# Triangular inverse on compact 32x32 blocks, and token statistics laid out with features on the partitions, in a gated delta-rule layer

## The chip, the cores and the metric

One Trainium2 chip, eight NeuronCores in two dies of four; the program runs on all eight at once. Cores share no work while it runs: each takes one quarter (512 tokens) of one of two sequences, and recomputes what it needs of the tokens before. The metric is the device time in microseconds of the slowest core. "PE" is TensorE, "DVE" VectorE, "ACT" ScalarE, "POOL" GpSimd, "SP" SyncE.

## What is computed

A feed-forward step, an attention-like layer and a second feed-forward step, in float32. The middle layer is the one that matters here. Sixteen heads, width 128 per head:

```python
q, k, v = short_conv(x @ Wq.T), short_conv(x @ Wk.T), short_conv(x @ Wv.T)   # 4 taps, silu
v_hat = einsum('bthk,vk->bthv', k, Wsv);  e = v_hat - v
s_l2 = sqrt(sum(e * e, -1) + 1e-6);  s_l1 = sum(abs(e), -1)
s_cos = 1 - sum(v_hat * v, -1) / (sqrt(sum(v_hat**2, -1) + 1e-6) * sqrt(sum(v**2, -1) + 1e-6) + 1e-6)
beta = sigmoid(mlp_b(s));  amp = mlp_a(s)               # s = [s_l2, s_l1, s_cos], 32 hidden units
g = -exp(A_log) * softplus(k / norm(k) * amp + dt_bias)
def step(S, q, k, v, g, b):                             # q, k normalised; over 2048 tokens
    S = S * exp(g)[..., None]
    delta = (v - einsum('bhk,bhkv->bhv', k, S)) * b
    S = S + k[..., None] * delta[..., None, :]
    return S, einsum('bhk,bhkv->bhv', q * scale, S)
```

Then the output is normalised per head, gated and projected by `Wo`.

## The kernel before

**Tiles and stages.** The tokens of a core are four tiles of 512 (`TT`), each four chunks of 128 (`NU`). The last tile is the core's own; only it needs queries and outputs. A head's work on a tile is cut into six stages: project, mix, scores, inverse, chunks, finish. The program runs in slots: slot `j` does the project stage of tile `j`, mix of tile `j-1`, scores of `j-2`, inverse of `j-3`, chunks of `j-4` and finish of `j-5` (for the own tile only). Sixteen heads of four tiles are 64 slots, written as one body of 16 and a loop of three more, with 5 slots of tail. What comes before and after (constants, first feed-forward, second feed-forward) is about a tenth of the time.

**The order.** Nothing is scheduled by a tool: in each slot every engine has a list of calls written out by hand (`for j in range(slots): ...` for POOL, PE, ACT and DVE), each engine runs its list in order, and semaphores, one for each kind of result, join them. A call that waits holds everything behind it on its engine. PE's two `wide` banks of PSUM are shared by eleven users in turn (`claim` waits for the reader of the bank's last content).

**Scores.** For seven levels, `products(j, l)` (PE, L795) makes the products of keys (and queries, in the own tile) between the left and right halves of blocks of 2, 4, ..., 128 tokens, for `l` below 5 as 16 matmuls of 32 output rows; `pick(j, l)` (DVE, L1402) copies those under a mask into a full 128x128 matrix per chunk, `lq`; `scale_up(j, l)` (DVE, L1421, L1424, L1426) multiplies decays into the keys for the next level.

**Inverse.** The unit triangular matrix of each chunk is inverted in seven levels in `N` (128 x 512). At each level PE makes `level_x` (L811, 16 matmuls, into `bt`), ACT copies it to `xl` (`take_x`, L1131), PE makes `correct` (L826, 16 matmuls), DVE copies that under the mask into `N` (`invert`, L1441), PE transposes all four chunks (`turn_t`, L837, four 128x128 transposes) and ACT copies half of the result to `T` (`take_t`, L1138) for the next level. POOL resets `N` to the identity (L615).

**Chunks.** Four times in a slot: `read_state` (PE, L865), `right_side` (DVE, L1453), `solve` (PE, L877), `take_w` (ACT, L1154), `write_state` (PE, L886), `new_state` (DVE, L1465). Each depends on the one before it.

**Statistics.** `predict` (PE, L740) makes `v_hat` with tokens on the partitions, in four products with the keys as weights. ACT sums squares and magnitudes over the free dimension with its accumulator (`sum_of`, L1033: four quantities, four chunks each), DVE does the same for `v_hat * v` (L1280). Only `k*k`, `q*q` and `q*k` are summed by PE, by products with a column of ones (`token_sums`, L753, 16 matmuls with one moving column each), and copied out by DVE (`take_sums`, L1292). ACT takes roots (`square_roots`, L1172), DVE makes `features`, which open the next slot's mix stage on POOL (`hidden`).

**Mix.** POOL `hidden` -> ACT silu -> POOL -> DVE `logits` -> ACT `beta_exp` -> DVE `coefficients` (L1343 to L1349) -> PE `spread` (L764, "bc_a") -> DVE `decay_logits` (L1357) -> ACT `soft_abs`, `soft_exp` (L1094, L1106) -> DVE `soft_delta` (L1372) -> POOL `soft_fix` (L676, L679) -> DVE `softplus` (L1379) -> ACT `decays` (L1123) -> DVE `decayed_keys`.

## Time and profile before

| | us |
|---|---|
| median of 3 runs | 2717.07 (2680.21 to 2727.51) |
| the profiled execution | 2692.53 |
| span of its slowest core (core 3) | 2690.8 |
| spans of the eight cores | 2662.1 to 2690.8 |
| mean granted TensorE clock of core 3 | 0.899 |

The page gives for each engine its busy time and share of the span. A slot is the stretch between two of ACT's copies of `kT` at its end; there are 64, so a microsecond in each slot is 64 in the total. "PEclk" is the TensorE clock granted in a stretch, as a share of full speed (2.4 GHz). PE's float32 products appear as two instructions each, its transposes as one.

### The profile page before, as it was taken

To read this page: it belongs to the slowest core of one execution; us is meant where nothing else is said; L and a number is where in the kernel's file an instruction comes from. 1 tells how busy PE (TensorE), PEld (TensorE's weight loads), DVE (VectorE), ACT (ScalarE), POOL (GpSimd) and SP (SyncE) were. 2 spreads that over 40 slices of the span, in tenths; PEclk is the share of its full clock that TensorE was granted. 3 is DMA by queue.
4 is the path that set the end of the run, shared out by engine and by line. 5 is a ranking of instruction groups with operands and counts; after the bars stand their busy time and mean duration, and the time that the engine had idled before them with its cause. 6 is when DMAs were issued, how large, how long until landed. Compare 5 with 4: busy or idle time off the path is not lost. (4 is left out here: it accounts for less than half of the span.)

```text
span 2690.8 us, 100025 instructions; the slowest of 8 cores (2662.1 to 2690.8 us)
## 1 busy us (share of the span) xinstructions
PE 2193.9 (82%) x40968; PEld 1526.3 (57%) x40968; DVE 2095.0 (78%) x5394; ACT 1566.9 (58%) x4759; POOL 723.2 (27%) x891
## 2 busy tenths in 40 slices
PE   4857887888888887878788888978788787888788
PEld 2435665656666565656566566656556565556553
DVE  5657888787787879888787878788788878888733
ACT  2255666566655666666656666566566666666511
POOL 1023332322222323232223323232133322333200
PEclk9978899999778999999779987799899999999799
DMA  3000000000000000000000000000000000000100
GB/s 122 12 1 14 3 15 3 15 3 2 15 2 15 2 16 3 15 2 3 16 3 15 2 15 3 15 3 3 16 2 15 3 15 3 15 3 3 67 2 36
DMA packets 16298, 34.88 MB, mean 13 GB/s; under 512 B 2528, under 2 KB 5472, under 8 KB 15456
## 3 DMA queue, kind: packets, MB, share of 16 engines
q1 hardware_dynamic: 15552, 27.10, 3.2%
q8 instruction: 332, 5.44, 0.8%
q10 hardware_dynamic: 288, 1.31, 0.1%
q14 instruction: 126, 1.03, 0.1%
HBM read 26.05 MB, written 2.36 MB: 11 GB/s over the span
## 5 line engine op out<-in xcount | busy, mean ns | idle before, releaser
L717 PE MATMUL h_ps_wide<-yT,wqkv 128*128 128x512 f32 x1152 | 586.5, 640 | 8.3 <-PEq L83 3.5
L1138 ACT COPY h_T<-h_ps_turn 128x256 f32<-128x256 f32 x384 | 142.7, 372 | 357.5 <-PE h_ps_turn L837 357.1
L1421 DVE TENSOR_TENSOR h_keys<-h_keys,h_decay_up 128x512 f32<-128x512 f32 x384 | 303.0, 789 | 36.3 <-PE h_ps_prods L795 32.7
L795 PE MATMUL h_ps_prods<-h_keys 128*32 128x16 f32 (+1 forms) x11776 | 244.2, 196 | 92.6 <-DVE h_keys L1424 34.6
L717 PEld LDWEIGHTS h_ps_wide<-yT,wqkv 128*128 128x128 f32 x1152 | 210.7, 201 | 186.8 <-issue 183.0
L837 PE MATMUL h_ps_turn<-ident,h_N 128*128 128x128 f32 x1536 | 274.4, 307 | 44.6 <-DVE h_N L1441 44.5
L1402 DVE COPY_PREDICATED lq<-mask,h_ps_prods 128x256 f32<-128x256 uint32 (+1 forms) x448 | 274.8, 613 | 5.0 <-PE h_ps_prods L795 4.9
L795 PEld LDWEIGHTS h_ps_prods<-h_keys 128*32 128x32 f32 x11776 | 195.8, 116 | 142.2 <-issue 68.7
L1131 ACT COPY xl<-h_ps_bt 128x256 f32<-128x256 f32 x384 | 143.7, 374 | 206.1 <-PE h_ps_bt L811 201.3
L837 PEld LDWEIGHTS h_ps_turn<-ident,h_N 128*128 128x128 f32 x1536 | 193.9, 155 | 101.3 <-DVE h_N L1441 65.0
L676 POOL TENSOR_TENSOR h_del<-h_u,h_del 128x512 f32<-128x512 f32 x64 | 81.6, 1275 | 620.9 <-DVE h_del L1372 620.9
L811 PEld LDWEIGHTS h_ps_bt<-h_T,lq 128*32 128x32 f32 x9728 | 158.1, 118 | 153.7 <-issue 106.0
L811 PE MATMUL h_ps_bt<-h_T,lq 128*32 128x16 f32 x9728 | 194.7, 193 | 56.3 <-issue 33.0
L1441 DVE COPY_PREDICATED h_N<-mask,h_ps_bt 128x256 f32<-128x256 uint32 x384 | 185.0, 482 | 66.2 <-PE h_ps_bt L826 62.8
L865 PE MATMUL h_ps_chain<-h_S,h_keys 128*128 128x128 f32 x480 | 121.4, 338 | 115.5 <-DVE h_S L1465 110.1
L658 POOL TENSOR_TENSOR h_hid<-h_feat,w 128x256 f32<-128x256 f32 x192 | 139.4, 726 | 277.5 <-DVE h_feat L1312 267.5
L826 PE MATMUL h_ps_bt<-h_N,xl 128*32 128x16 f32 x9728 | 192.7, 192 | 18.8 <-ACT xl L1131 11.9
L826 PEld LDWEIGHTS h_ps_bt<-h_N,xl 128*32 128x32 f32 x9728 | 151.1, 117 | 89.3 <-ACT xl L1131 53.4
L639 POOL TENSOR_TENSOR h_sq_kk<-h_keys 128x512 f32<-128x512 f32 x64 | 72.3, 1129 | 399.2 <-ACT h_keys L1019 399.2
L865 PEld LDWEIGHTS h_ps_chain<-h_S,h_keys 128*128 128x128 f32 x480 | 84.4, 208 | 165.7 <-DVE h_S L1465 126.4
L1266 DVE SCALAR_TENSOR_TENSOR h_v<-h_raw,h_convw,h_v 128x512 f32<-128x512 f32 x192 | 161.8, 843 | 10.1 <-ACT h_v L1011 6.9
L1010 ACT COPY h_raw<-h_ps_wide 128x512 f32<-128x512 f32 x144 | 84.8, 589 | 124.6 <-PE h_ps_wide L717 122.2
(207 smaller groups left out, 4921.8 us busy)
## 6 DMA issues: line engine op xcount, KB each, us to landing
wqkv<-in_wq SPq DMA_DIRECT2D x17, 256.0 KB, 2.8
wqkv<-in_wk SPq DMA_DIRECT2D x17, 256.0 KB, 3.4
wqkv<-in_wv SPq DMA_DIRECT2D x17, 256.0 KB, 3.7
yT<-in_wo SPq DMA_DIRECT2D x1, 4096.0 KB, 16.1
f_x<-in_x SPq DMA_DIRECT2D x3, 1024.0 KB, 9.2
ffn_w<-in_ffn_w SPq DMA_DIRECT2D x1, 1024.0 KB, 5.2
bwT_kept<-bwT SPq DMA_DIRECT2D x1, 1024.0 KB, 4.1
x<-in_x SPq DMA_DIRECT2D x1, 1024.0 KB, 14.1
```

Source lines behind the costliest of these rows:

```text
L717: mm = pe.matmul(out[:, :], M["wqkv"][:, n % 2, x, t * P:(t + 1) * P], M["yT"][:, t, i * TT:(i + 1) * TT], start=(t == 0), stop=(t == sh.k ...
L795: mm = pe.matmul(out[rows, 0:nq, first:first + n, :], M["k"][:, i % 4, u * P + rows.start:u * P + rows.stop], right[:, :, u * per + first: ...
L811: mm = pe.matmul(out[right, first:first + n, :], scores("inverse", j)[:, 0, u * P + right.start:u * P + right.stop], pairs(M["T"][:, :], l ...
L826: mm = pe.matmul(out[left, first:first + n, :], M["xl"][:, u * P + left.start:u * P + left.stop], pairs(M["N"][:, i % 2, :], l)[:, u * per ...
L837: mm = pe.transpose(PS["turn"][:, u * P:(u + 1) * P], M["N"][:, i % 2, u * P:(u + 1) * P], M["ident"][:, :])
L865: mm = pe.matmul(PS["chain"][:, 0:P], keys("chunks", j)[:, 0, u * P:(u + 1) * P], M["S"][:, u % 2, :], start=True, stop=True)
L1131: act.copy(pairs(M["xl"][:, :], l)[:, :, 0, :], flat(PS["bt"][:, 0:256], l)).then_inc(Sm["bt_out"], 1)
L1138: act.copy(pairs(M["T"][:, :], l + 1)[:, :, 0, :], pairs(PS["turn"][:, :], l + 1)[:, :, 0, :]).then_inc(Sm["t_out"], 1)
L1266: dve.scalar_tensor_tensor(taps(i, x), M["raw"][:, x, t:t + TT], M["convw"][:, x * TAPS + t:x * TAPS + t + 1], taps(i, x), ALU.mult, ALU.a ...
L1402: dve.copy_predicated(out, left_of_pair(l, nq * NU), src).then_inc(Sm["picked"], 1)
L1421: dve.tensor_tensor(kk, kk, both_decays(dl, l), ALU.mult).then_inc(Sm["scaled"], 1)
L1441: dve.copy_predicated(out, left_of_pair(l, NU), src).then_inc(Sm["inv"], 1)
```

## The change

**Inverse.** Up to level 4 everything lies inside 32x32 diagonal blocks, so these are now kept compact: `NT` holds, for four chunks, the inverse and its transpose as two 128 x 128 tiles (four blocks side by side, one per partition quarter). `begin_inverse` writes the identity plus level 0 into a PSUM bank `acc` with 24 matmuls; at levels 1 to 4 `level_x` makes 16 products of 32x32 and `grow` adds 32 of them into `acc`: the correction of the inverse and, by a product with the operands exchanged, of its transpose. So no transpose and no DVE step stands in the chain: `take_x` and `take_n` on ACT copy between the two PE steps. `spread_blocks` (6 matmuls with 128 moving columns) lays the blocks out in 128x128 form; `take_n(5)` is two copies, and the last, `take_n(6)`, stands at the end of ACT's slot. `turn_t`, `take_t`, `invert` and POOL's reset go.

**Scores.** `pick` copies the keys' part under a compact mask (64 elements per partition for four chunks at levels 0 to 4), and as it is at levels 5 and 6; the queries' part goes to `seen` by a copy of its own, in the own tile only.

**Statistics.** `predict` has the weights `wsv` stationary: one product of 512 columns, `v_hat` with features on the partitions. ACT makes each of the four quantities with one 128x512 instruction, DVE `v_hat * v` with one; all sums are made by `token_sums`, in two calls: `kk, qq, qk, vv` where the call stood, and `hv, hh, ae, ee` near the end of PE's slot. `take_sums` goes: ACT and DVE read the sums in PSUM. `square_errors` moves ahead of `decays`.

```diff
-                for u in range(NU):
-                    mm = pe.matmul(out[:, u * P:(u + 1) * P], M["k"][:, i % 4, u * P:(u + 1) * P], M["wsv"][:, :], start=True, stop=True)
-                mm.then_inc(Sm["vhat"], 1)
+                pe.matmul(out[:, :], M["wsv"][:, :], M["k"][:, i % 4, :], start=True, stop=True).then_inc(Sm["vhat"], 1)
...
+            def begin_inverse(j):
...
+                need(pe, picked, picked.upto(j - 1))
+                need(pe, n_out, n_out.upto(j - 1))
...
+                for c in range(4):
+                    q = quarter(c)
+                    pe.matmul(acc[q, 0:256].rearrange("p (n h) -> p n h", h=32), eye[q, :], eye[q, :].unsqueeze(1).broadcast_to([32, 8, 32]),
+                              start=True, stop=False, skip_group_check=True)
...
+            def spread_blocks(j):
...
+                need(pe, n_out, n_out.at(j, NEAR))
...
+                for c in range(4):
+                    q = quarter(c)
+                    pe.matmul(inv[q, :, 32 * c:32 * c + 32], M["ident"][:, q], M["NT"][:, 0, :].rearrange("p (u c) -> p u c", c=32), start=True, stop=True)
...
+                if l < NEAR:
+                    need(pe, n_out, n_out.at(j, l))
+                    for u in range(NU):
+                        for c in range(4):
+                            q, cols = quarter(c), slice(u * 32, u * 32 + 32)
+                            mm = pe.matmul(inv[q, u * P + 64:u * P + 96], near_block(i, l)[q, cols], M["NT"][q, 1, cols], start=True, stop=True)
...
+                if l < NEAR:
+                    for u in range(NU):
+                        for c in range(4):
+                            q, cols = quarter(c), slice(u * 32, u * 32 + 32)
+                            pe.matmul(acc[q, cols], xl[q, cols], N[q, cols], start=False, stop=True, skip_group_check=True)
+                    for u in range(NU):
+                        for c in range(4):
+                            q, cols = quarter(c), slice(u * 32, u * 32 + 32)
+                            mm = pe.matmul(acc[q, 128 + u * 32:160 + u * 32], N[q, cols], xl[q, cols], start=False, stop=True, skip_group_check=True)
...
-                for u in range(NU):
-                    a = act.activation(M["sq"][name][:, u * P:(u + 1) * P], src[:, u * P:(u + 1) * P], func,
-                                       accum_out=M["sum"][:, n, to.start + u:to.start + u + 1])
-                a.then_inc(Sm["sq_act"], 1)
...
+                act.activation(M["sq"][name][:, :], src, func).then_inc(Sm["sq_act"], 1)
...
+                need(act, grown, grown.at(j, l + 1))
...
+                if l < NEAR:
+                    need(act, x_ready, x_ready.at(j, l))
+                    act.copy(M["NT"][:, :, :], PS["acc"][:, 0:256].rearrange("p (two c) -> p two c", two=2)).then_inc(Sm["n_out"], 1)
...
                 square_predictions(j)
                 error_magnitudes(j)
+                square_errors(j)
                 decays(j)
-                take_t(j, 5)
+                take_n(j, 5)
```

Three places of the lists, in a slot whose project tile is not the own one.

PE between the spread of `bc_a` and `write_state(j, 2)`, before (`h_ps_turn` is the bank of the transposes, `h_ps_chain` that of the chunks stage):

```order
L764 MATMUL h_ps_wide<-ident,h_coef 128x128 x3
L826 MATMUL h_ps_bt<-h_N,xl 32x16 [waits h_inv,h_bt_out]
L826 MATMUL h_ps_bt<-h_N,xl 32x16 x15
L877 MATMUL h_ps_chain<-h_rhs,h_N 128x128 [waits h_rhs]
L795 MATMUL h_ps_prods<-h_keys 32x2x32 [waits h_picked,h_scaled]
L795 MATMUL h_ps_prods<-h_keys 32x2x32 x7
L837 MATMUL h_ps_turn<-ident,h_N 128x128 [waits h_t_out,h_inv]
L837 MATMUL h_ps_turn<-ident,h_N 128x128 x3
L753 MATMUL h_ps_sums<-ones,h_sq_kk 32x1 [waits h_sq_pool,h_sums_out]
L753 MATMUL h_ps_sums<-ones,h_sq_kk 32x1 x15
L886 MATMUL h_ps_chain<-h_w,h_kT 128x128 [waits h_w_out]
```

The same place after:

```order
L886 MATMUL h_ps_acc<-h_NT,h_xl 32x32 x15
L890 MATMUL h_ps_acc<-h_xl,h_NT 32x32 x16
L945 MATMUL h_ps_chain<-h_rhs,h_N 128x128 [waits h_rhs]
L808 MATMUL h_ps_prods<-h_keys 32x2x32 [waits h_picked,h_scaled]
L808 MATMUL h_ps_prods<-h_keys 32x2x32 x7
L842 MATMUL h_ps_inv<-h_NT,ident 32x4x32 [waits h_n_out]
L842 MATMUL h_ps_inv<-h_NT,ident 32x4x32 x3
L845 MATMUL h_ps_acc<-h_NT,ident 32x4x32 x2
L762 MATMUL h_ps_sums<-ones,h_sq_kk 32x1 x15
L762 MATMUL h_ps_sums<-ones,h_sq_vv 32x1 [waits h_sq_act]
L762 MATMUL h_ps_sums<-ones,h_sq_vv 32x1 x15
L954 MATMUL h_ps_chain<-h_w,h_kT 128x128 [waits h_w_out]
```

Where the transposes stood (waiting for DVE), `spread_blocks` now stands and waits for ACT's `take_n(4)`; `write_state(j, 2)` is behind it.

PE at the end of the slot, from `solve(j, 3)` on, before:

```order
L877 MATMUL h_ps_chain<-h_rhs,h_N 128x128 [waits h_rhs]
L811 MATMUL h_ps_bt<-h_T,lq 64x64 [waits h_bt_out,h_t_out,h_picked]
L811 MATMUL h_ps_bt<-h_T,lq 64x64 x3
L886 MATMUL h_ps_chain<-h_w,h_kT 128x128 [waits h_w_out]
L847 MATMUL h_ps_wide<-ident,h_keys 128x128 [waits h_xraw,h_scaled]
```

And after:

```order
L872 MATMUL h_ps_inv<-h_T,h_far_pairs 64x64 [waits h_n_out,h_picked]
L872 MATMUL h_ps_inv<-h_T,h_far_pairs 64x64 x3
L762 MATMUL h_ps_sums<-ones,h_sq_hv 32x1 x15
L762 MATMUL h_ps_sums<-ones,h_sq_hh 32x1 [waits h_sq_act]
L762 MATMUL h_ps_sums<-ones,h_sq_hh 32x1 x15
L762 MATMUL h_ps_sums<-ones,h_sq_ae 32x1 [waits h_sq_act]
L762 MATMUL h_ps_sums<-ones,h_sq_ae 32x1 x15
L762 MATMUL h_ps_sums<-ones,h_sq_ee 32x1 [waits h_sq_act]
L762 MATMUL h_ps_sums<-ones,h_sq_ee 32x1 x15
L954 MATMUL h_ps_chain<-h_w,h_kT 128x128 [waits h_w_out]
```

Four groups of sums now stand ahead of the slot's last `write_state`.

ACT around the decays, before and then after:

```order
L1106 ACTIVATE h_u<-h_u 128x512 [waits h_uexp]
L1138 COPY h_T<-h_ps_turn 128x8x32 [waits h_bt,h_t_turn]
L1154 COPY h_w<-h_ps_chain 128x128 [waits h_o_out,h_to_s,h_wps]
L1100 ACTIVATE h_x<-h_x,h_dth 128x512 [waits h_uexp]
L1112 ACTIVATE h_ln<-h_u,ones 128x512 [waits h_uexp]
L1131 COPY xl<-h_ps_bt 128x8x32 [waits h_corr,h_bt]
L1033 ACTIVATE h_sq_hh,sum<-h_ps_wide 128x128 x3
L1033 ACTIVATE h_sq_ae,sum<-h_sq_e 128x128 x3
L1138 COPY h_T<-h_ps_turn 128x4x64 [waits h_bt,h_t_turn]
```

```order
L1167 ACTIVATE h_u<-h_u 128x512 [waits h_uexp]
L1205 COPY h_NT<-h_ps_acc 128x256 [waits h_x_ready,h_grown]
L1161 ACTIVATE h_x<-h_x,h_dth 128x512 [waits h_uexp]
L1173 ACTIVATE h_ln<-h_u,ones 128x512 [waits h_uexp]
L1194 COPY h_xl<-h_ps_inv 128x128 [waits h_grown,h_x_ready]
L1096 ACTIVATE h_sq_hh<-h_ps_wide 128x512 [waits h_sums,h_evh]
L1096 ACTIVATE h_sq_ae<-h_sq_e 128x512 [waits h_sums,h_evh]
L1096 ACTIVATE h_sq_ee<-h_sq_e 128x512 [waits h_sums,h_evh]
L1208 COPY h_T<-h_ps_acc 64x256 [waits h_wps,h_grown]
L1209 COPY h_N<-h_ps_inv 64x4x64
```

`take_n(4)` (L1205) stands behind `soft_exp` as `take_t(4)` did; `take_n(5)` (L1208, L1209) stands behind all three statistics.

## Rows read from the trace of the kernel before

**Rows 1.** The page: busy us, share of the span, instructions.
```profile
PE 2193.9 (82%) x40968; PEld 1526.3 (57%) x40968; DVE 2095.0 (78%) x5394; ACT 1566.9 (58%) x4759; POOL 723.2 (27%) x891
```

**Rows 2.** Stretches: length; busy us of PE, PEld, DVE, ACT, POOL; granted clock, DMA.
```profile
1006.60:1041.80 35.20, 27.11 (x610) 18.66 (x609) 30.52 (x78) 25.12 (x76) 12.86 (x14) 1.00 0.01 2
1041.80:1078.10 36.30, 29.02 (x610) 20.64 (x609) 33.76 (x83) 21.98 (x70) 10.95 (x13) 0.95 0.01 3
1078.10:1111.10 33.00, 27.97 (x613) 20.18 (x612) 29.09 (x74) 21.95 (x69) 11.15 (x13) 0.95 0.01 3
1111.10:1152.50 41.40, 36.23 (x706) 25.65 (x706) 32.44 (x91) 25.86 (x83) 10.82 (x14) 0.96 0.08 23
1333.00:1370.00 37.00, 31.37 (x574) 21.71 (x571) 33.62 (x82) 22.73 (x65) 12.03 (x14) 0.79 0.01 3
```

**Rows 3.** Waits of PE from 400 to 2400 us: total, times, longest.
```profile
PE h_ps_chain L865 <- DVE h_S L1465: 97.2, 60, 2.7
PE h_ps_turn L837 <- DVE h_N L1441: 31.8, 53, 0.7
PE h_ps_prods L795 <- DVE h_keys L1424: 29.5, 35, 1.7
```

**Rows 4.** PE in the slot from 1078 us: start, us, instruction, idle before.
```profile
1081.02 0.60 PE L837 MATMUL h_ps_turn<-ident,h_N 128*128 128x128 f32 x4
...
1086.41 0.66 PE L837 MATMUL h_ps_turn<-ident,h_N 128*128 128x128 f32 x4 [0.67 <-DVE h_N L1441]
...
1088.46 1.12 PE L717 MATMUL h_ps_wide<-yT,wqkv 128*128 128x512 f32 x2
...
1095.50 0.49 PE L865 MATMUL h_ps_chain<-h_S,h_keys 128*128 128x128 f32 x2 [1.82 <-DVE h_S L1465]
...
1096.84 1.06 PE L740 MATMUL h_ps_wide<-wsv,h_keys 128*128 128x128 f32 x8
...
1098.44 0.65 PE L764 MATMUL h_ps_wide<-ident,h_coef 128*128 128x128 f32 x4 [0.17 <-DVE h_coef L1349]
...
1100.82 0.43 PE L753 MATMUL h_ps_sums<-ones,h_sq_kk 128*32 128x1 f32 x32
1101.72 0.49 PE L886 MATMUL h_ps_chain<-h_w,h_kT 128*128 128x128 f32 x2 [0.47 <-ACT h_w L1154]
...
1107.84 0.71 PE L811 MATMUL h_ps_bt<-h_T,lq 128*64 128x64 f32 x8
```

**Rows 5.** PE at the head of the slot from 1041 us.
```profile
1047.06 0.46 PE L795 MATMUL h_ps_prods<-h_keys 128*32 128x32 f32 x32 [1.71 <-DVE h_keys L1424]
```

**Rows 6.** DVE groups by form, 400 to 2400 us: busy, mean ns, idle before.
```profile
L1441 DVE COPY_PREDICATED h_N<-mask,h_ps_bt 128x256 f32<-128x256 uint32 x317 | 152.8, 482 | 36.8 <-PE h_ps_bt L826 33.9
...
L1402 DVE COPY_PREDICATED lq<-mask,h_ps_prods 128x256 f32<-128x256 uint32 x279 | 145.3, 521 | 0.4 <-PE h_ps_prods L795 0.4
...
L1402 DVE COPY_PREDICATED lq<-mask,h_ps_prods 128x512 f32<-128x512 uint32 x91 | 81.3, 894 | 1.8 <-PE h_ps_prods L795 1.8
...
L1441 DVE COPY_PREDICATED h_N<-mask,lq 128x256 f32<-128x256 uint32 x53 | 47.5, 896 | 0.4
```

**Rows 7.** DVE in the slot from 1078 us.
```profile
1090.90 0.75 DVE L1266 SCALAR_TENSOR_TENSOR h_v<-h_raw,h_convw,h_v 128x512 f32<-128x512 f32 x1 [0.21 <-ACT h_v L1011]
...
1095.11 0.34 DVE L1465 SCALAR_TENSOR_TENSOR h_S<-h_S,h_chunk_decay,h_ps_chain 128x128 f32<-128x128 f32 x1
...
1097.41 0.17 DVE L1343 TENSOR_SCALAR h_ebeta<-h_ebeta 128x4 f32<-128x4 f32 x1 [0.94 <-ACT h_ebeta L1077]
```

**Rows 8.** ACT in the same slot.
```profile
1100.61 0.63 ACT L1106 ACTIVATE h_u<-h_u 128x512 f32<-128x512 f32 x1
1101.15 0.35 ACT L1138 COPY h_T<-h_ps_turn 128x256 f32<-128x256 f32 x1
...
1103.05 0.29 ACT L1033 ACTIVATE h_sq_hh<-h_ps_wide 128x128 f32<-128x128 f32 x1
...
1105.95 0.73 ACT L1123 ACTIVATE h_decay<-h_x,h_neg_ah 128x512 f32<-128x512 f32 x1 [0.57 <-DVE h_x L1379]
```

More of the change, by code:

```diff
@@ L792, in products @@
                 for u in range(NU):
-                    out = PS["prods"][:, :, u * 64:(u + 1) * 64].rearrange("p q (n h) -> p q n h", h=1 << l)
-                    for rows, _, first, n in block_pairs(l):
-                        mm = pe.matmul(out[rows, 0:nq, first:first + n, :], M["k"][:, i % 4, u * P + rows.start:u * P + rows.stop],
+                    for rows, first, n in block_pairs(l):
+                        at_k, at_q = u * kept, TT // 2 + u * 64 + (first << l)
+                        out = bank[rows, at_k:at_k + kept]
+                        out = bass.AP(out.tensor, out.offset, [out.ap[0], [at_q - at_k, nq], [1 << l, n], [1, 1 << l]])
+                        mm = pe.matmul(out, M["k"][:, i % 4, u * P + rows.start:u * P + rows.stop],
@@ L819, in correct @@
                 i = tile("inverse", j)
-                need(pe, bt_out, bt_out.at(j, l))
-                need(pe, inv, inv.at(j, l))
-                per = 64 >> l
-                for u in range(NU):
-                    out = flat(PS["bt"][:, 256 + u * 64:256 + (u + 1) * 64], l)
-                    for left, right, first, n in block_pairs(l):
-                        mm = pe.matmul(out[left, first:first + n, :], M["xl"][:, u * P + left.start:u * P + left.stop],
-                                       pairs(M["N"][:, i % 2, :], l)[:, u * per + first:u * per + first + n, 1, :], start=True, stop=True)
@@ L828, in correct @@
-                mm.then_inc(Sm["corr"], 1)
-            def turn_t(j, l):
-                if not runs("inverse", j):
-                    return
-                i = tile("inverse", j)
-                need(pe, inv, inv.at(j, l + 1))
-                need(pe, t_out, t_out.at(j, l))
-                for u in range(NU):
-                    mm = pe.transpose(PS["turn"][:, u * P:(u + 1) * P], M["N"][:, i % 2, u * P:(u + 1) * P], M["ident"][:, :])
-                mm.then_inc(Sm["t_turn"], 1)
+                need(pe, x_out, x_out.at(j, l))
@@ L937, in _ @@
                 out_products(j, 1)
-                correct(j, 1)
+                grow(j, 1)
                 products(j, 2)
-                turn_t(j, 1)
                 write_state(j, 0)
@@ L945, in _ @@
                 read_state(j, 1)
-                correct(j, 2)
+                grow(j, 2)
                 out_products(j, 2)
@@ L962, in _ @@
                 out_products(j, 4)
-                correct(j, 4)
+                grow(j, 4)
                 solve(j, 2)
                 products(j, 5)
-                turn_t(j, 4)
-                token_sums(j)
+                spread_blocks(j)
+                token_sums(j, ("kk", "qq", "qk", "vv"))
                 out_products(j, 5)
@@ L971, in _ @@
                 read_state(j, 3)
-                correct(j, 5)
+                grow(j, 5)
                 gate_rows(j)
@@ L982, in _ @@
                 turn_k(j)
-                correct(j, 6)
+                grow(j, 6)
         @block.scalar
@@ L1039, in square_values @@
                     return
-                need(act, v_out, v_out.at(j, 1))
-                sum_of(j, "vv", values("project", j), ACT.Square, VV)
+                need(act, silu, silu.at(j, nth(SILU, j, XV)))
+                square_of(j, "vv", M["v"][:, tile("project", j) % 2, :], ACT.Square)
             def square_predictions(j):
@@ L1220, in _ @@
                 square_q(j)
-                take_t(j, 3)
+                take_n(j, 3)
                 normed(j)
@@ L1243, in _ @@
                 take_k(j)
+                take_n(j, 6)
         @block.vector
@@ L1574, in _ @@
                 new_state(j, 2)
-                take_sums(j)
                 scale_up(j, 5)
-                invert(j, 5)
                 softplus(j)
```

328 lines of the change are left out of this document (188 added, 140 removed).

## The prediction

> **What bounds the kernel now.** I read the page's busy shares first, then the busy time in four neighbouring slots, then who waits for whom, and last the instructions of one slot in order of time. The page [rows 1] has PE at 82% and DVE at 78%: two engines near the bound and neither at it. The four slots of one head [rows 2] take 35.2, 36.3, 33.0 and 41.4 us, 145.9 together. PE works 27 to 29 us in the first three and 36.2 in the own tile's project slot, DVE 29 to 34. So each has some 5 us of idle time in every slot, in a hand-over between the two. The waits of PE [rows 3] name the partner: DVE, above all its `new_state` (97.2 us in the 2000 us window, about 53 slots, so 1.8 a slot), then the transposes waiting for `invert` (0.6 a slot) and the products waiting for `scale_up` (0.56 a slot).
>
> The slot from 1078 us [rows 4, 7, 8] shows where the time is set. (a) From its start to the last projection of v, ending at 1089.6, PE is busy but for 0.67 us before a transpose. (b) From there two ACT copies, then DVE without a pause from 1090.90 (with 0.21 us idle before it) to the end of `new_state(1)` at 1095.45, release `read_state(2)` at 1095.50: 5.9 us paced by DVE, in which PE idles 1.82. (c) The spread of `bc_a` at 1098.44 waits for the coefficients, which DVE began only after waiting 0.94 for ACT's exponential. (d) From there to `level_x(6)` at 1107.84 runs the softplus chain over ACT, DVE and POOL: 9.4 us. (e) From `level_x(6)` to the slot's end, 3.3 us, PE again.
>
> **What the change costs and saves, by engine.** DVE loses the seven `invert` copies, 0.90 + 6 x 0.48 = 3.8 us a slot [rows 6]. A masked copy takes 0.52 us for 256 elements and 0.89 for 512 [rows 6]; on that line (an estimate) one of 64 takes 0.24. Seven picks of 0.52 become five of 0.24 and two of about 0.3: 1.8 less, and 0.8 less in the own tile's slot, where the queries' copies (7 x 0.52) are added to 1.8 and replace 7 x 0.89. The rest (one product for four, no `take_sums`) I put at 0.4. DVE thus drops by 5 to 6 us of its 29 to 34.
>
> PE. Out: six groups of four transposes, 0.60 to 0.66 each as modelled, some 0.5 to the next start [rows 4], 3 to 3.7 us together. `predict` goes from eight instructions in 1.06 us to two with 512 columns, 1.12 at most [rows 4]: nothing. In: 16 products of 32 columns take 0.46 us [rows 5] with four column groups side by side, so `grow` with 32 of them costs 0.3 to 0.46 more than `correct` at each of four levels, 1.2 to 1.8. `begin_inverse` moves 256, 128 and 32 columns in groups of four: at 1.12 us for 512 columns [rows 4] at most 0.55 + 0.28 + 0.46 = 1.3, I take 1.1. `grow(5)` with 13 products for 8 adds 0.4. `spread_blocks`, 6 products of 128 columns: 0.5 if the groups overlap, 1.7 if one by one; the 0.46 of [rows 5] speaks for overlap, I take 0.5. Sums: five more groups of 0.43 [rows 4], 2.1 at most, and about 1.5 back to back. Together 4.7 to 5.2 in, 3.3 out: PE gets some 1 to 1.5 us more per slot, at DVE's gain of five. That is why the answer depends on which waits vanish.
>
> The one price no row bounds well is that of row groups. All small products of before have 128 active rows [rows 5]; the new ones use 32 rows and 32 columns on the diagonal of the array and write one bank. If they overlap like those of [rows 5], the sum above holds. If they go one by one, 32 columns cost 0.06 to 0.07 us a product at the rate of [rows 4], `level_x` is 0.5 dearer at each of four levels, `grow` 1.0, `begin_inverse` 2.5: 8.5 us more in the slot. I take the first, because column groups overlap in one bank in [rows 5]. The Trainium skill, TensorEngine Tiling (Array Packing), section Restrictions and Gotchas, says that different row tiles cannot access the same PSUM bank at the same time; by that rule the second sum would hold, and no run here shows it.
>
> **The sum by stretches of a slot.** (a) Out two transpose groups (1.1) and the wait for `invert` (0.6); in `begin_inverse` (1.1) and `grow(1)` (0.3): -0.3 in a slot like this. Slots from 1006 and 1041 us have 8.1 and 7.3 us without PE work against 5.0 and 5.2 in the other two [rows 2], and 1.71 of the second's lie at its head, waiting for `scale_up(0)` behind `invert(0)` and a pick [rows 5]; with 1.5 to 2 us less DVE work ahead of it that wait goes. I take -1.9 for these two, -0.5 for the others: -1.2 on average. (b) Only `pick(3)` stands on DVE's path: -0.2. (c) Coefficients set it, not PE; the transposes removed here are hidden by DVE's 0.94 wait for ACT [rows 7]: -0.2. (d) New chain from the spread, with 0.7 for the spread, 0.7 for `decay_logits` and then ACT 0.73 (taken like the decay) + 0.63 [rows 8]: `take_n(4)`, 0.35, ends near 3.1 us, and only then can `spread_blocks` go, a new wait of PE of about a microsecond. Then 0.5 + 0.7 for sums, `write_state(2)` from 4.2 (it began 3.3 after the spread before [rows 4]), `level_x(5)` to 5.1, ACT's `take_x` to 5.4, three statistics of 0.6 each to 7.2 (two took from 1103.05 to about 1105.4, with the decay at 1105.95 [rows 8]), decays 0.73, `take_n(5)` 2 x 0.35, `level_x(6)` at 8.6. That is 0.8 under the 9.4 of this slot, which ran part of it at low clock; I take -0.3 on average. What is behind the late `write_state(2)` is `new_state(2)`, `scale_up(5)` and softplus on DVE, which come to 6.9 and just fit. (e) Four groups of sums stand ahead of `write_state(3)`: +1.25, less 0.3 of waits for `take_x(6)` that now lie beside them: +0.95. Sum -0.95 a slot. At low clock (the stretch at 0.79 took 37.0 us where one at 0.95 took 33.0 [rows 2]) PE paces more and its added work counts, so I take -0.75 over all, x 64 = -48 us: 2692.5 - 48 = 2645 against the profiled execution, which lies 0.9% under the median shown and inside its runs. The blanking of two more banks and the constants is once a program, 1 to 2 us, and left out. POOL's reset of `N` is off every wait named here: nothing.
>
> **Rivals.** *More of DVE's time comes back.* If `read_state(2)`'s wait (1.8 a slot [rows 3]) went too, since DVE meets its taps with no arrears, and the clock held higher with fewer full-array transposes: 2 us a slot, 2560. Against it: in (b) DVE's work begins with ACT's copies and only 0.3 of it is removed.
>
> *Nothing.* The waits move: `spread_blocks` for `take_n(4)`, `level_x(6)` for `take_n(5)` behind the third statistic, and (e) grows by the full 1.7. Then (d) is 0 to +0.5 and (e) +1.4, and the slot is where it was: 2680 to 2710. For it: PE's own work rises.
>
> *Slower by the tail of the slot.* If `spread_blocks` goes one by one (1.7, not 0.5), everything behind `write_state(2)` is 1.2 later, (d) is +0.9 and the sum +0.25; with PE at low clock half the time it reaches +1: 2750. It decides from the point where `level_x(6)` comes later than 9.4 us after the spread.
>
> *Slower by row groups.* One mechanism, small products one by one: +8.5 - 0.75, nearly all on PE's path, x 64: about 3190.
>
> **How the numbers follow.** Chances: the forecast 0.45, more 0.12, nothing 0.22, slower by `spread_blocks` 0.12, by row groups 0.09. A difference of 2% (54 us) is about what this kernel's measurement tells from none. The forecast's own spread, 2600 to 2675, lies mostly but not wholly beyond it, so faster by over 2% is 0.35 + 0.12 = 0.47; within 2% 0.10 + 0.22 + 0.02 = 0.34; slower 0.19. The range leaves out the row groups and the outer halves of the rivals on both sides: 2570 to 2745.
>
> **What would show it.** PE's waits for `invert` gone, and the wait of 1.71 at the head with them; DVE busy 25 to 29 a slot; PE about 1 us more; `read_state(2)` still waiting 1.5 to 1.8; a new wait of about 1 us before `spread_blocks` on ACT; the groups of 32 x 32 products at 0.46 for 16 (0.9 or more would be the row groups); sums at about 0.3 a group. The forecast is wrong if `level_x(6)` comes more than 9.4 us after the spread of `bc_a`, or if the heads of the slots don't shorten.

## The result, and the profile after

| | before | after |
|---|---|---|
| median, us | 2704.27 (2680.21 to 2727.51, 4 runs) | 2874.53 (2870.22 to 2895.07, 4 runs) |
| ratio to before | | 1.0676, 95% interval 1.0563 to 1.079 |
| span of the slowest core in the profiled execution | 2690.8 | 2876.5 |
| spans of the eight cores | 2662.1 to 2690.8 | 2855.3 to 2876.5 |

The changed kernel is 6.8% slower, 2874.53 us; the forecast was 2645. In some executions of either kernel the cores of one die show a lower clock and take some per cent longer; all ratios here compare executions without that. The page of the changed kernel: busy time and instructions, then the granted clock of PE in 40 slices of the span (9 is 90% or more of full speed).

```profile
PE 2479.0 (86%) x61960; PEld 1686.6 (59%) x61960; DVE 1689.9 (59%) x4469; ACT 1429.9 (50%) x3095; POOL 667.3 (23%) x836
...
PEclk9968888888788888878888978877789878877699
```

The clock row of the kernel before:

```profile
PEclk9978899999778999999779987799899999999799
```

Against [rows 1] DVE has lost 405 us, as it should, and PE has gained 285 us and half as many instructions again (61960 for 40968). The clock row is the one to stop at: six slices of 40 at 0.9 or more, where the kernel before has 27. The four slots of one head show it slot by slot (columns as in [rows 2]):

```profile
1059.80:1100.50 40.70, 37.26 (x962) 24.98 (x955) 23.05 (x68) 22.75 (x50) 10.33 (x13) 0.78 0.01 3
1100.50:1137.20 36.70, 30.16 (x897) 20.63 (x897) 29.42 (x81) 19.85 (x45) 10.09 (x12) 0.94 0.02 4
1137.20:1175.10 37.90, 32.95 (x937) 22.52 (x938) 22.39 (x59) 19.92 (x43) 10.01 (x12) 0.86 0.01 3
1175.10:1226.20 51.10, 45.45 (x1068) 32.47 (x1072) 24.26 (x64) 23.89 (x55) 10.56 (x13) 0.77 0.07 20
```

Set beside [rows 2]: where the clock was granted at 0.94 the slot takes 36.7 us against 36.3, where it was 0.77 it takes 51.1 against 41.4. DVE now works 22 to 29 us a slot and waits for PE. PE's waits from 400 to 2400 us (total, times, longest):

```profile
PE h_ps_inv L860 <- ACT h_NT L1205: 50.2, 110, 1.0
PE h_ps_inv L842 <- ACT h_NT L1205: 39.8, 47, 1.0
PE h_ps_chain L933 <- DVE h_S L1520: 37.0, 34, 2.0
PE h_ps_prods L808 <- issue: 32.6, 18, 6.4
PE h_ps_sums L762 <- issue: 15.8, 14, 2.4
...
PE h_ps_prods L808 <- DVE h_keys L1494: 1.9, 10, 0.2
```

The wait of `read_state` for the state (L933) is 37.0 for 97.2 in [rows 3], the head's wait for `scale_up` 1.9 for 29.5, and `invert` is gone. New are the waits for ACT's `take_n`: ahead of `level_x` (L860) and ahead of `spread_blocks` (L842).

**Where the own tile's slot goes.** PE's instructions, in order of time (start, us, instruction, idle before):

```profile
1178.32 9.78 PE L725 MATMUL h_ps_wide<-yT,wqkv 128*128 128x512 f32 x16
...
1195.30 0.45 PE L860 MATMUL h_ps_inv<-h_NT,h_near_pairs 32*32 32x32 f32 x32
...
1208.85 0.43 PE L842 MATMUL h_ps_inv<-h_NT,ident 128*32 128x128 f32 x8 [0.98 <-ACT h_NT L1205]
...
1210.41 0.39 PE L762 MATMUL h_ps_sums<-ones,h_sq_vv 128*32 128x1 f32 x27
1213.23 0.27 PE L762 MATMUL h_ps_sums<-ones,h_sq_vv 128*32 128x1 f32 x3 [2.43 <-issue]
1213.43 0.79 PE L954 MATMUL h_ps_chain<-h_w,h_kT 128*128 128x128 f32 x2
...
1218.16 1.12 PE L808 MATMUL h_ps_prods<-h_keys 128*64 128x64 f32 x8
```

and the same queries' and keys' projections in the own tile's slot of the kernel before:

```profile
1111.84 7.10 PE L717 MATMUL h_ps_wide<-yT,wqkv 128*128 128x512 f32 x16 [0.25 <-ACT h_kT L1146]
```

Two things stand there. PE stops for 2.43 us inside the sums, with no wait that the profile knows ("issue"). And what follows is slow: the clock of three stretches, ahead of the stop, in it, and behind it (length, busy us, granted clock third from the end):

```profile
1203.00:1210.40 7.40, 5.63 (x235) 4.07 (x235) 4.59 (x14) 6.33 (x13) 1.50 (x2) 1.00 0.01 2
1210.80:1213.20 2.40, 0.00 (x0) 0.00 (x0) 0.00 (x0) 0.00 (x0) 0.98 (x3) 0.54 0.00 0
1213.50:1226.20 12.70, 12.70 (x244) 10.87 (x248) 5.78 (x17) 6.89 (x20) 0.00 (x0) 0.50 0.01 3
```

PE is busy for all of the last 12.7 us, at 1.2 GHz. The fall is not the work of this stop: a mean of 0.54 over the stop puts it only 0.2 us behind the stop's start, so what brought it on lies ahead: a wait of 0.98 us, `spread_blocks` and the sums. The 9.78 us for the projections, in place of 7.10, are the same thing at the slot's head: they follow the small products of the slot before.

**An account of a head.** For every kind of PE instruction I took its mean cost from start to start (idle time out) at a granted clock of 1.00, times its count: PE's work at full clock. What its busy time is longer than that is the loss to the clock. It is an estimate, worked out from the trace: with other cores, or with the products sorted more finely, up to 2 us a head move between work and clock, while head and idle time stay. The loss holds two things, the time at 1.2 GHz and a third level, a granted 0.81, that only some cores show: in the kernel before four of the eight stand there for 19% of the time, which makes up about 1.7 of its 9.5 us, and in the changed kernel none does. Means over 12 heads on each of four cores, us per head of four slots; "share" is the part of the time at 1.2 GHz (three cores, 300 to 2500 us):

| kernel | ratio to before | head | = idle | + work at full clock | + loss to the clock | share |
|---|---|---|---|---|---|---|
| before | 1 | 151.3 | 24.7 | 117.0 | 9.5 | 13% |
| after | 1.0676 | 163.0 | 18.6 | 124.3 | 20.0 | 33% |
| e1 inverse alone | 1.0224 | 156.1 | 19.9 | 117.6 | 18.6 | 30% |
| e2 sums alone | 1.0423 | 158.1 | 23.8 | 122.7 | 11.7 | 18% |
| e4 wide sums | 1.2594 | 196.1 | 16.7 | 146.6 | 32.8 | 50% |
| f1 filled, after | 1.065 | 163.4 | 14.1 | 138.3 | 11.1 | 17% |
| f2 filled, before | 0.9859 | 149.2 | 19.7 | 124.1 | 5.4 | 7% |
| f3 filled, inverse alone | 1.0176 | 155.5 | 15.6 | 129.4 | 10.5 | 16% |
| f4 filled more, after | 1.1061 | 171.5 | 10.7 | 151.1 | 9.7 | 8% |
| g1 idle turns, inverse alone | 1.0233 | 154.2 | 16.7 | 128.5 | 9.0 | 15% |
| g2 predict moved, before | 0.99 | 149.1 | 23.8 | 118.1 | 7.2 | 8% |
| g3 predict moved, after | 1.08 | 165.1 | 18.1 | 124.4 | 22.5 | 35% |
| g4 predict moved, inverse alone | 1.0415 | 158.9 | 19.0 | 118.4 | 21.4 | 33% |
| i2 sums apart, after | 1.0489 | 159.6 | 17.7 | 125.1 | 16.7 | 28% |
| h2 idle turns, after | 1.0759 | 164.5 | 15.5 | 134.2 | 14.8 | 22% |
| h3 idle turns and sums apart, after | 1.037 | 158.3 | 12.9 | 135.7 | 9.7 | 16% |
| i3 predict and turns in the waits, before | 0.9788 | 147.7 | 22.6 | 121.4 | 3.7 | 5% |

After less before: idle -6.1, work +7.3, clock +10.5, together +11.7 a head, x 16 heads = 187 us, the difference of the two spans (186). The time at 1.2 GHz comes in stretches. In the kernel before there are 4.5 of them a head, of 4.3 us each; in the changed kernel 6.1 of 9.2 us. So the clock falls somewhat more often, and above all it stays low twice as long.

### The profile page after: what moved, and what is told of

Read it like the earlier page. It is cut to its first block and busy times, and to the rows that moved or that the text cites. A ratio compares the mean times of both kernels' runs of the same rounds, so it can differ in the third digit from the quotient of the medians.

```text
span 2876.5 us, 138639 instructions; the slowest of 8 cores (2855.3 to 2876.5 us)
## 1 busy us (share of the span) xinstructions
PE 2479.0 (86%) x61960; PEld 1686.6 (59%) x61960; DVE 1689.9 (59%) x4469; ACT 1429.9 (50%) x3095; POOL 667.3 (23%) x836
## 5 line engine op out<-in xcount | busy, mean ns | idle before, releaser
L725 PE MATMUL h_ps_wide<-yT,wqkv 128*128 128x512 f32 x1152 | 658.1, 708 | 7.5 <-PEq L84 6.1
L1205 ACT COPY h_NT<-h_ps_acc 128x256 f32<-128x256 f32 x320 | 117.4, 367 | 340.5 <-PE h_ps_acc L830 329.6
L1194 ACT COPY h_xl<-h_ps_inv 128x128 f32<-128x128 f32 x320 | 85.2, 266 | 302.7 <-PE h_ps_inv L860 210.7
L860 PEld LDWEIGHTS h_ps_inv<-h_NT,h_near_pairs 32*32 32x32 f32 x8192 | 99.7, 112 | 206.0 <-issue 114.0
L1520 DVE SCALAR_TENSOR_TENSOR h_S<-h_S,h_chunk_decay,h_ps_chain 128x128 f32<-128x128 f32 x240 | 82.4, 343 | 200.4 <-PE h_ps_chain L954 145.6
L860 PE MATMUL h_ps_inv<-h_NT,h_near_pairs 32*32 32x32 f32 x8192 | 126.1, 199 | 68.5 <-ACT h_NT L1205 65.8
L1338 DVE SCALAR_TENSOR_TENSOR h_v<-h_raw,h_convw,h_v 128x512 f32<-128x512 f32 x192 | 155.5, 810 | 18.1 <-ACT h_v L1076 14.4
L933 PE MATMUL h_ps_chain<-h_S,h_keys 128*128 128x128 f32 x480 | 122.4, 341 | 49.8 <-DVE h_S L1520 45.7
L1338 DVE SCALAR_TENSOR_TENSOR h_keys<-h_raw,h_convw,h_keys 128x512 f32<-128x512 f32 x192 | 143.0, 745 | 29.6 <-ACT h_keys L1076 29.1
L933 PEld LDWEIGHTS h_ps_chain<-h_S,h_keys 128*128 128x128 f32 x480 | 85.2, 210 | 108.1 <-DVE h_S L1520 70.2
L890 PE MATMUL h_ps_acc<-h_xl,h_NT 32*32 32x32 f32 x8192 | 131.0, 197 | 17.6 <-issue 17.5
L954 PE MATMUL h_ps_chain<-h_w,h_kT 128*128 128x128 f32 x512 | 139.1, 358 | 5.8 <-ACT h_w L1227 4.1
L1227 ACT COPY h_w<-h_ps_chain 128x128 f32<-128x128 f32 x256 | 67.2, 263 | 135.0 <-PE h_ps_chain L945 134.1
```

The source lines that it names most:

```text
L725: mm = pe.matmul(out[:, :], M["wqkv"][:, n % 2, x, t * P:(t + 1) * P], M["yT"][:, t, i * TT:(i + 1) * TT], start=(t == 0), stop=(t == sh.k ...
L860: mm = pe.matmul(inv[q, u * P + 64:u * P + 96], near_block(i, l)[q, cols], M["NT"][q, 1, cols], start=True, stop=True)
L890: mm = pe.matmul(acc[q, 128 + u * 32:160 + u * 32], N[q, cols], xl[q, cols], start=False, stop=True, skip_group_check=True)
L933: mm = pe.matmul(PS["chain"][:, 0:P], keys("chunks", j)[:, 0, u * P:(u + 1) * P], M["S"][:, u % 2, :], start=True, stop=True)
L954: mm = pe.matmul(PS["chain"][:, 2 * P:3 * P], M["kT"][:, i % 2, u * P:(u + 1) * P], M["w"][:, u * P:(u + 1) * P], start=True, stop=True)
L1194: act.copy(M["xl"][:, 0:128].rearrange("p (u c) -> p u c", c=32), inv[:, :, 64:96]).then_inc(Sm["x_out"], 1)
```

## The experiments

**One part alone.** e1 has the compact inverse and its picks with the statistics of the kernel before, e2 the reverse.

```diff
 e1:
-                token_sums(j, ("kk", "qq", "qk", "vv"))
+                token_sums(j)
...
-                token_sums(j, ("hv", "hh", "ae", "ee"))
 e2, to the kernel before: the same lines the other way round; errors, ACT's sums, predict, features with them
```

> The compact inverse with the statistics made as before (tokens on the partitions, ACT's running sums, one group of sums for the keys). Theory 'clock': the changed kernel is slower because TensorE stands at 1.2 GHz for 32 to 34% of the time (12 to 13% before), after stretches in which it ran only small products; both parts add small products and this one removes the 24 transposes a slot, so it alone gives 2740 to 2820 us with 20 to 28% at 1.2 GHz. Rival 'sums': it is the five groups of sums on PE's path and the wait for them; then this kernel is as fast as before or faster, 2640 to 2710 us, with 12 to 15% at 1.2 GHz.

> The new statistics with the inverse as before, transposes and masked copies included. Theory 'clock': the transposes hold the clock, so only a few per cent of time more at 1.2 GHz (13 to 20%) and 2690 to 2760 us. Rival 'sums': the extra groups stand on PE's path whatever the inverse does, 2780 to 2850 us.

e1: 1.0224 (1.0099 to 1.0348), 2776 us as the clock's theory said, with a share of 28 to 31% that is above its 20 to 28%. e2: 1.0423 (1.0331 to 1.0516), 2821 us as its rival said, with a share of 18% as the clock's theory said. So neither theory holds alone; the two parts cost 2.2% and 4.2%, which is about the whole. The account tells them apart: the inverse gives 4.8 us of idle time a head, adds 0.6 us of work and loses 9.1 to the clock; the sums add 5.7 us of work, lose 2.2 to the clock and give back 0.9 of idle time.

**The sums with the full array.**

```diff
-                        for c in range(4):
-                            mm = pe.matmul(PS["sums"][32 * c:32 * c + 32, ...], M["sq"][name][:, u * P + 32 * c:...], M["ones"][:, :], ...)
+                        mm = pe.matmul(PS["sums"][:, n * NU + u:n * NU + u + 1], M["sq"][name][:, u * P:(u + 1) * P], M["ones"][:, :], ...)
```

> The changed kernel with each group of sums as 4 products of the full array instead of 16 of 32 columns of it (same squares, same results). Theory 'clock' with the full array counting: share at 1.2 GHz a little lower (28 to 31%), 2830 to 2870 us. If the number of small products on PE were the cost (16 in 0.31 to 0.46 us), a group falls to 0.2 to 0.3 and the time to 2820 to 2850 us with the share unchanged. If four full loads of weights cost more than 16 quarter ones, 2875 to 2910 us.

1.2594 (1.2475 to 1.2713): far above all three ranges. The groups by form from 400 to 2400 us (busy, mean ns), the loads of the weights and the products of one square:

```profile
L761 PEld LDWEIGHTS h_ps_sums<-ones,h_sq_ee 128*128 128x128 f32 x328 | 74.3, 331 | 0.0
```
```profile
L761 PE MATMUL h_ps_sums<-ones,h_sq_ee 128*128 128x1 f32 x328 | 75.2, 351 | 0.0
```

A load of full weights and its one column take 0.23 us each time (75.2 / 328), two records a product, so a square costs 8 x 0.23 = 1.8 us, where in the changed kernel's trace the 16 quarter products of one square start some 0.25 us after those of the last at 2.4 GHz and 0.43 to 0.45 at 1.2. PE is busy 90% of the span with this, and half of the time it stands at 1.2 GHz: a busy PE is no guard against the low clock.

**Work that nobody reads.** f1 to f4 add full-array products where PE waits: f1 the 17 of the cut below, f2 only the 8 ahead of `read_state(2)`, f3 the 8 and the 5, f4 12, 8 and 6 at the three places and 6 more ahead of the last sums. An earlier form, e3, gave no result: its products wrote a bank of PSUM that ACT could be reading at the time.

```diff
+            def keep_busy(j, count):
...
+                for _ in range(count):
+                    pe.matmul(PS["sums"][:, 384:512], M["ident"][:, :], M["wsv"][:, :], start=True, stop=True)
...
+                keep_busy(j, 8)
                 read_state(j, 2)
...
+                keep_busy(j, 5)
                 spread_blocks(j)
                 token_sums(j, ("kk", "qq", "qk", "vv"))
+                keep_busy(j, 4)
```

> The changed kernel with 17 more products a slot (full array, 128 columns, into a corner of the bank of sums that nobody reads; no work is left out): 8 ahead of read_state(2) and 5 ahead of spread_blocks, where PE waits anyway, and 4 behind the first groups of sums. Theory 'clock' (the loss is the time at 1.2 GHz behind stretches in which PE idles or runs only small products): the share at 1.2 GHz falls from 32-34% to 22% or less and the time to 2780 to 2840 us, although PE does more. Rival 'added work' (PE's new instructions on the path cost what they cost): 17 products of 0.11 to 0.21 us, less the 1.5 to 2.5 us that lie in the waits, add 0.4 to 1 us a slot, 2900 to 2940 us.

> The kernel before with the 8 products ahead of read_state(2) alone, in its wait of 1.8 us. Theory 'clock': the stretch behind that wait, where 40 to 76% of the samples stand at 1.2 GHz, runs at 2.4; the share falls from 12-13% to under 8% and the time by 1 to 2%, to 2660 to 2700 us. Rival: nothing or +1%, 2700 to 2745 us.

> The compact inverse alone (statistics as before) with 8 products ahead of read_state(2) and 5 ahead of spread_blocks. Without them it took 2776 us with 28 to 31% at 1.2 GHz. Theory 'clock': its PE work at full clock is that of the kernel before and its waits are 4.8 us a head shorter, so with the clock held (under 18% at 1.2 GHz) it takes 2690 to 2740 us. Rival: 2780 to 2820 us.

> As the first of these but with 12, 8 and 6 products at the three places and 6 more ahead of the last groups of sums. Theory 'clock': the share at 1.2 GHz falls further than with 17, under 15%, while the products that lie in no wait cost 1 to 1.5 us a slot: 2800 to 2870 us. Rival 'added work': 2960 to 3040 us.

f1: 1.065 (1.0614 to 1.0685) at 17%. By the clock's share the theory holds, by the time it missed and the rival's range begins where it fell. One product is two records and cost 0.21 us at full clock, the upper end of what was taken: the 17 added 14.0 us of work a head. Of these, 4.5 came back as idle time and 8.9 from the clock. Without an effect of the clock this kernel would be 9.5 us a head slower than the changed one; it is as fast. f2: 0.9859 (0.969 to 1.0028), share 7%: both as the clock's theory said for the kernel before, though the interval reaches 1. f3: 1.0176 (1.0112 to 1.0241), 2777 us, just under its rival's range, although the share fell to 16%. f4: 1.1061 (1.0984 to 1.1138), from executions of 3010 and 3017 us, inside the rival's range: the share fell to 8% as the clock's theory asked, but the added work lies in no wait any more. f4's row of the account is from an execution of 3090 us, with a granted 0.81 for 29 to 51% of the time on one die, and is not to be set against the others.

**The transposes put back.** g1 takes e1 and puts six groups of four transposes a slot where `turn_t` stood; they turn a constant, and their result is read by nobody.

```diff
+            def idle_turns(j, late=0):
...
+                for _ in range(NU):
+                    pe.transpose(PS["sums"][:, 384:512], M["wsv"][:, :], M["ident"][:, :])
...
                 begin_inverse(j)
+                idle_turns(j)
...
                 products(j, 2)
+                idle_turns(j)
```

> The compact inverse alone (2776 us, 28 to 31% of the time at 1.2 GHz) with six groups of four transposes a slot put where the change had taken them out; they turn a constant into a corner of the bank of sums that nobody reads. Theory 'clock, because the transposes are gone': the share at 1.2 GHz goes back to 12 to 18%, so that some 15 us of added work a head, less 4 to 6 that lie in waits, are mostly given back: 2780 to 2830 us. Rival (the clock has to do with the new small products, not with the transposes taken out): the share stays at 24% or more and the time goes to 2880 to 2960 us.

1.0233 (1.0186 to 1.028), 15% at 1.2 GHz for e1's 1.0224 and 30%. It did better than the theory asked: 10.9 us more work a head for nothing, since 3.2 lay in waits and 9.6 came back from the clock. The transposes that the change removed had paid for themselves. That it is the transposing is not said by this: f3's plain full-array products, against e1, add 11.8 us of work and get back 4.3 of idle time and 8.1 from the clock, nearly the same. Nor is it PE's idle time alone, since the changed kernel idles less than the one before and stands at 1.2 GHz more.

**Real work in the wait.** g2, g3 and g4 move one call, in the kernel before, the changed one and e1.

```diff
+                predict(j)
                 read_state(j, 2)
                 turn_v(j)
-                predict(j)
```

> The kernel before with predict (8 products of the full array, real work that is needed anyway) moved ahead of read_state(2), into PE's wait of 1.8 us there. Theory 'clock': the wait is filled, the stretch behind it runs at 2.4 GHz (share under 8%, 12 to 13% before) and the time falls to 2610 to 2670 us. Rival (the coefficients on DVE set the stretch behind anyway): 2690 to 2730 us.

> The changed kernel with predict moved ahead of read_state(2) in the same way, no work added. Theory 'clock': the share at 1.2 GHz falls from 32-34% to 24-28% and the time to 2790 to 2840 us; the slots' ends stay at 1.2 GHz, since nothing there is changed. Rival: 2865 to 2890 us.

> The compact inverse alone with predict moved ahead of read_state(2). Theory 'clock': from 2776 us and 28-31% to 2690 to 2740 us and 20 to 25%, so still no faster than the kernel before by more than 1%. Rival: 2765 to 2790 us.

g2: 0.99 (0.9858 to 0.9942), a gain, but 1 us outside what was expected. g3: 1.08 (1.0754 to 1.0845) and g4: 1.0415 (1.0374 to 1.0456), slower than the changed kernel (1.0617 in i1, 1.053 to 1.0705) and than e1, against both theories. The waits of g3 (400 to 2400 us) say where it went:

```profile
PE h_ps_inv L860 <- ACT h_NT L1205: 79.1, 124, 1.6
...
PE h_ps_wide L774 <- ACT h_vT L1144: 17.2, 24, 1.3
PE h_ps_sums L762 <- issue: 13.4, 12, 2.7
PE h_ps_chain L933 <- DVE h_S L1520: 7.6, 18, 0.9
```

The wait for the state is filled (7.6 for 37.0), and the one ahead of `level_x` grew from 50.2 to 79.1, since `predict` had stood there and covered it: waits of over 1 us for `take_n` are now 2.5 a head, and the changed kernel has none. The account has 2.5 us a head more lost to the clock. That `predict` had also parted the small products is likely, not shown.

**The stops.** By a stop is meant idle time of PE of over 1 us that the profile puts down to "issue": nothing that it shows ended the wait. Over all eight cores there are 0.4 a head in the kernel before, 1.9 in the changed one and in g3, and 1.6 in e1 and g1. The DMA view of the stretch of 5 us around the stop at 1210.8 has one transfer, of the queue that brings PE's instructions:

```profile
q8 instruction: 1, 0.02, 1.7%
```

It began 2.59 us before PE went on. So it is for each of the 25 stops between 400 and 2500 us on this core (1.2 to 2.8 us long, and two of over 6 us at the borders of the loop's body): a transfer of 16 KB began 2.2 to 3.0 us ahead of its end, though such transfers come only once in 5.8 us (493 in 2876). The page counts 493 of these transfers for PE, [rows 1]'s kernel has 332. PE has 1922 records a slot (products and loads of weights) for 1266, and the own tile's first four squares are 256 of them in some 1.3 us. The Trainium skill, Runtime: NRT & Kernel Launch, section Instruction fetch mechanics, has the buffers refilled in blocks of 16 KiB, 256 instructions, and calls the cost mostly hidden; the sizes agree with the trace, the hiding does not hold here.

The stops and the low clock go together in part. Of the 22 stops that begin at full clock on this core, 21 are followed by a fall to 1.2 GHz, 0.2 to 3.4 us after they begin. But of the 6.1 falls a head (four cores) only 1.3 come within 5 us behind the start of a stop, and they hold 9.5 of the 56 us a head at 1.2 GHz; and g1 has half of e1's share with as many stops. Nor do waits of other kinds account for the rest: 3.6 of the 4.5 falls a head in the kernel before have a wait of PE of over 1 us, of any kind, in the 5 us ahead, but only 2.8 of the 6.1 in the changed kernel. So the stops go with a part of the loss to the clock, and the smaller one. h1 sets the sums apart to see whether their place is the cause; h2 and h3 add g1's transposes to the changed kernel and to h1.

```diff
 h1:
                 predict(j)
+                token_sums(j, ("kk",))
...
-                token_sums(j, ("kk", "qq", "qk", "vv"))
+                token_sums(j, ("qq", "qk"))
...
                 spread(j, "bc_c", 0, bc_c)
+                token_sums(j, ("vv",))
...
-                token_sums(j, ("hv", "hh", "ae", "ee"))
+                token_sums(j, ("hv", "hh"))
...
                 turn_k(j)
+                token_sums(j, ("ae", "ee"))
```

> The changed kernel with its groups of sums set apart among other products (kk behind predict, vv behind the spread of bc_c, ae and ee behind turn_k) instead of four and four together; nothing added or left out. In the changed kernel's trace PE stops for 1.9 to 2.4 us inside the four groups, ready but with no instruction to issue, about 2.3 to 2.7 us after a transfer of 16 KB of instructions begins, and the clock falls to 1.2 GHz behind it. Theory 'run of small products outruns the instructions': the stops of over 1 us with no releaser fall from 2.0 a head to about 1, the share at 1.2 GHz from 32-34% to 25-29%, the time to 2790 to 2850 us. Rival (where the sums stand makes no difference): 2860 to 2890 us.

> The changed kernel with the six groups of four idle transposes a slot at the old places, nothing else. In the compact inverse alone they added 11 us of work a head at full clock and gave back 3.2 of idle time and 9.6 of what the low clock cost. If the same holds with the new sums, the share at 1.2 GHz falls from 32-34% to 17-21% and the time is 2840 to 2890 us. Rival (the sums keep the clock low whatever else stands there): share over 26%, 2950 us or more.

> Both together: idle transposes at the old places and the sums set apart. If the two causes are separate, their effects add: share under 15%, 2780 to 2840 us. If both act on the same stretch at the slot's end, no better than the better of the two.

> The changed kernel once more, on the same chip and in the same rounds as the next two, as the measure for them: 1.06 to 1.075 of before.

> The sums set apart, once more with five rounds, since the first comparison had too few undisturbed runs. Its profiled execution had 27 to 30% of the time at 1.2 GHz where the changed kernel has 32 to 34%, and as many stops without a releaser (2.2 a head against 2.0). If the gain of about 1% was real: 1.045 to 1.06 of before. If it was the chip: 1.06 to 1.075.

h1 took 2840 and 2846 us beside 2695 and 2708 of the kernel before, too few for an interval. Its repetition i2 gives 1.0489 (1.0401 to 1.0577) against 1.0617 (1.053 to 1.0705) for the changed kernel in the same rounds (i1). These intervals overlap, since both hold the spread of the kernel before; set against each other, 2840 to 2855 us stand against 2875 to 2881, a gain of 1.1%. But the stops did not go: 1.9 a head in i2 and 2.1 in h1. PE waits no longer in the sums, it waits in the products (h1, 400 to 2400 us; in the changed kernel 32.6 us in 18 times):

```profile
PE h_ps_prods L808 <- issue: 51.0, 35, 7.0
```

What fell was the share at 1.2 GHz. h2: 1.0759 (1.0564 to 1.0954), 2919 to 2946 us, above the range of its theory and under its rival's; the share fell to 22%, just over what was expected, and it is no gain, with 3.4 stops a head. h3: 1.037 (1.0206 to 1.0534), 2823 us as expected, 16% and 1.3 stops: each edit alone brings 1% or nothing, both together 3%. Of the 20.0 us a head that the changed kernel loses to the clock, h3 has 9.7.

**Faster than both.** The kernel before with `predict` ahead of `read_state(2)`, four idle transposes behind it, and four ahead of the spread of `bc_a`.

```diff
+                predict(j)
+                idle_turns(j)
                 read_state(j, 2)
                 turn_v(j)
...
-                predict(j)
...
+                idle_turns(j)
                 spread(j, "bc_a", 1, bc_a)
```

> The kernel before with predict ahead of read_state(2), four idle transposes behind it in the same wait, and four ahead of the spread of bc_a. With predict alone moved it was 1.0% faster than before (0.986 to 0.994) with 8 to 9% at 1.2 GHz. Theory 'clock': under 6% and 0.97 to 0.985 of before, 2640 to 2670 us. Rival (what is left is DVE's path): 0.985 to 0.995.

> The kernel before with predict and eight idle transposes in PE's waits, once more with five rounds. Theory 'clock': 0.975 to 0.99 of before. Rival (the granted 0.81, at which this version stood for about half of the time, takes the gain back): 0.99 to 1.0.

h4: 0.9825 (0.9561 to 1.0089), which does not tell it from the kernel before; six of its cores stood at a granted 0.81 for 43 to 54% of the time and two for 22%, and by the same account that cost 6 us a head. i3, the same kernel on another chip and with more rounds: 0.9788 (0.9715 to 0.9862), 2658.44 us, 5% at 1.2 GHz. That is a gain, though whether of more than 2% stays open. Its clock from 600 to 2400 us (third from the end):

```profile
600.00:2400.00 1800.00, 1514.63 (x31059) 1072.46 (x31060) 1516.54 (x3939) 1153.19 (x3557) 541.29 (x653) 0.96 0.03 8
```

The kernel before stood at 0.89 in this stretch (on a core with 18% of its time at the granted 0.81, where this one has 7%), the changed one at 0.83. i3 is faster than both kernels, with more work for PE than the one before: 4.4 us a head more, for which 2.1 come back as idle time and 5.8 from the clock, some of that from the 0.81.

## Why the prediction was wrong, point by point

The stretches of a slot, means over 192 slots on four cores. The slot's border is ACT's copy of `kT`, which now runs earlier against PE, so (a) and (e) stand together:

| stretch | before | after | difference | forecast |
|---|---|---|---|---|
| (a) + (e) level_x(6) to the slot's end, and its start to the last projection | 18.1 | 20.7 | +2.6 | -0.25 |
| (b) to read_state(2) | 6.4 | 6.2 | -0.2 | -0.2 |
| (c) to the spread of bc_a | 4.1 | 3.6 | -0.5 | -0.2 |
| (d) to level_x(6) | 9.2 | 10.3 | +1.0 | -0.3 |

- **PE's work** was put at +1 to +1.5 us a slot; at full clock it is +7.3 / 4 = +1.8. The terms themselves, 4.7 to 5.2 in and 3.3 out, make 1.4 to 1.9: the prices were right, and the figure drawn from them was 0.4 too low. The sums come to 5.7 / 4 = 1.4 (1.5 was taken), the inverse with its picks to 0.15 (0 to 0.4 by the terms).
- **Row groups.** `level_x`, 32 records for 16 products of 32 x 32, takes 0.45 us; they overlap in one bank, on the diagonal. The rule of the Trainium skill (TensorEngine Tiling (Array Packing), Restrictions and Gotchas) that different row tiles cannot access one bank at a time does not hold for this layout; the rival of 3190 us is out.
- **DVE** works 24.8 us a slot in the four slots shown; 25 to 29 was forecast. What this bought is the idle time of PE below.
- **Waits.** The head's wait and `invert`'s are gone, as forecast. `read_state(2)` was to wait 1.5 to 1.8 us still; it waits 37.0 us in 2000, 0.8 a slot. `spread_blocks` waits 0.85 (39.8 / 47), as forecast. The wait of `level_x` for `take_n`, 50.2 us in 2000 or 1.0 a slot, stood in no term. Idle time fell by 6.1 / 4 = 1.5 us a slot, where work +1.25 and -0.75 in all had asked for 2.
- **(d)** was to be 0.3 shorter, and the prediction named its own test: wrong if `level_x(6)` comes more than 9.4 us after the spread. It comes at 10.3 on average, at 11.7 in the own tile's slot, where ACT's `take_x(5)`, the statistics and the decay stand behind PE's stop and its low clock.
- **The step that failed** is the term for the clock: "-0.95 a slot", taken as "-0.75" because "at low clock PE paces more". It priced the share at 1.2 GHz that the trace of before had, and took it as given. The change moves it, from 13 to 33% of the time: 10.5 us a head or 2.6 a slot, x 64 = 168 of the 229 us by which the forecast missed (some 200 with the products sorted more finely). g1 shows where it sits for the inverse: "Out: six groups of four transposes, 3 to 3.7 us together" was counted as a saving, and it was none. The first rival even had the sign reversed ("the clock held higher with fewer full-array transposes").
- **Without the clock** the account is +7.3 - 6.1 = +1.2 a head, +19 us where the forecast had -48, which is about the rest of the miss. That is the rival "nothing", and what it named was there: the waits moved.

What is left open: why the low clock lasts for 12 us and more with PE fully busy on products of mixed size, and what starts the falls with no stop ahead of them, nearly four in five. i2, h2 and h3 show that both the order and the added transposes lower the share, not by which mechanism.

## What to carry to other kernels

Before pricing an edit of PE's work, read the granted clock by stretch and ask what holds it up: full-array products that look like overhead, here the transposes, may pay for themselves, and taking them out for small tiled ones can cost more than it saves. Count PE's instructions too, since here a run of some hundred that each take a few nanoseconds outran their supply. A wait of PE can be filled with full-array work that is needed anyway (g2, 1% gained), but only where that work was not covering another wait (g3 and g4, 2% lost).
